# Signs by lane, and a later evacuation, in the residual quantizer of a fused scan and feed-forward kernel

**Trace summary.** The page is one execution under the profiler, slowest core; times in us unless marked ns, Lnnn a source line. Parts: engine busy times, 40 slices in busy tenths (PEclk is TensorE's granted clock), DMA queues, the critical chain, the costliest instruction groups (busy, mean ns, idle before and its releaser), DMA issues.

```text
span 8462.5 us, 47369 instructions; the slowest of 8 cores (8392.5 to 8462.5 us)
## 1 busy us (share of the span) xinstructions
PE 3376.7 (40%) x13138; PEld 1357.1 (16%) x13138; DVE 4176.8 (49%) x3305; ACT 2916.8 (34%) x2394; POOL 350.1 (4%) x663
## 2 busy tenths in 40 slices
PE   2101021120778777777776000152325050505076
PEld 0000000000333333333332000021102020202032
DVE  4754656657444444444445454544444544454411
ACT  3421221222444444444443333333333333333311
POOL 2011000000000000000000000000000000000000
PEclk7555555555988888888887555565656565757587
DMA  8995010011444433333332111121313141304132
GB/s 211 324 324 171 20 40 20 20 37 40 117 112 119 121 119 124 122 118 124 117 125 77 35 43 47 58 102 63 126 45 121 34 149 50 122 30 147 42 122 99
DMA packets 217445, 853.57 MB, mean 101 GB/s; under 512 B 34656, under 2 KB 34656, under 8 KB 159840
## 3 DMA queue, kind: packets, MB, share of 16 engines
q1 hardware_dynamic: 83376, 436.26, 15.2%
q0 software_dynamic: 78512, 313.60, 12.2%
q10 hardware_dynamic: 55296, 100.69, 3.9%
HBM read 694.24 MB, written 167.77 MB: 102 GB/s over the span
## 4 chain that ended last, share of the span: by engine, by line
DVE 44%; ACT 28%; DMA 11%; issue 6%; PE 6%; ACTq 1%; POOL 1%; DVEq 1%; POOLq 0%; SPq 0%
DVE zt L80 15%; ACT mq L80 12%; DMA ub<-u_sp 4%; DVE res L80 3%; DVE paby L80 3%; PE pout L1361 3%; ACT wqt L80 3%; ACT wqs L80 3%; DMA wmean<-wgvt 3%; DMA qo_sp<-qo_t 2%; DVE sg_t L80 2%; DVE gc_t L80 2%; DVE u_r L80 2%; DVE Mx L80 2%; ACT gc_t L80 2%
## 5 line engine op out<-in xcount | busy, mean ns | idle before, releaser
L1361 PE MATMUL pout<-q_r,qo_r 128*128 128x512 bf16 x4096 | 1022.8, 420 | 1679.6 <-ACT o_ts L80 856.0
L80 DVE SCALAR_TENSOR_TENSOR zt<-mq,zt 128x1024 f32<-128x1024 f32 x896 | 1097.8, 1225 | 1066.1 <-ACT mq L80 986.2
L1090 PE MATMUL pvg<-q,qwv 128*128 128x512 bf16 x4096 | 1066.1, 420 | 733.0 <-DVE u_r L80 573.0
L80 ACT ACTIVATE mq<-zt,pbh 128x2048 f32<-128x2048 f32 x448 | 896.6, 2001 | 1267.7 <-DVE zt L80 1267.7
L1095 PE MATMUL pvg<-q,qwg 128*128 128x512 bf16 x4096 | 940.6, 383 | 0.0
L1361 PEld LDWEIGHTS pout<-q_r,qo_r 128*128 128x128 bf16 x4096 | 431.3, 106 | 2275.2 <-issue 2094.1
L80 ACT ACT_TABLE_LOAD x81 | 103.9, 1283 | 1693.1 <-DVE q L80 404.3
L1090 PEld LDWEIGHTS pvg<-q,qwv 128*128 128x128 bf16 x4096 | 430.1, 106 | 1338.6 <-issue 981.3
L1095 PEld LDWEIGHTS pvg<-q,qwg 128*128 128x128 bf16 x4096 | 404.3, 99 | 494.1 <-issue 46.7
L1461 PE MATMUL pout<-o_ts,onesc 128*1 128x512 f32 x128 | 65.0, 673 | 883.4 <-DVE o_ts L80 883.4
L80 DVE SCALAR_TENSOR_TENSOR qo_t<-woqt,woqs 128x1024 bf16<-128x1024 f32 x128 | 156.8, 1225 | 438.0 <-DMA qo_sp<-qo_t 329.4
(11 more groups left out here) (149 smaller groups left out, 3610.3 us busy)
## 6 DMA issues: line engine op xcount, KB each, us to landing
wld<-wgvt SPq DMA_DIRECT2D x128, 1024.0 KB, 4.9
qo_r<-qo_sp SPq DMA_DIRECT2D x128, 1024.0 KB, 5.0
wmean<-wgvt SPq DMA_DIRECT2D x64, 1024.0 KB, 7.4
wmean<-wgvt POOLq DMA_DIRECT2D x64, 1024.0 KB, 10.9
wo_r<-woutT POOLq DMA_DIRECT2D x128, 512.0 KB, 5.3
u_sp<-u_r POOLq DMA_DIRECT2D x64, 1024.0 KB, 5.1
ub<-u_sp POOLq DMA_DIRECT2D x256, 256.0 KB, 4.3
wmean<-woutT SPq DMA_DIRECT2D x64, 512.0 KB, 12.6
```

Source lines behind the costliest of these rows:

```text
L80: r = f(*a, **kw)
L1090: t.matmul(pvg[:, 2 * q * TS:(2 * q + 1) * TS], qwv[:, r * 2048 + k * 128:r * 2048 + (k + 1) * 128], q1[:, (ts * DC + k) * TS:(ts * DC + k ...
L1361: last = t.matmul(pout[:, d * TS:(d + 1) * TS], qo_r[:, base + d * 128:base + (d + 1) * 128], rhs, start=(j == 0), stop=(j == HC - 1))
```

**Timings so far.**

| quantity | value |
|---|---|
| device time, median of 2 runs | 8424.19 us (8407.93 to 8440.44) |
| the profiled execution | 8464.09 us, span of its slowest core 8462.5 us |
| PE busy | 3376.7 us (40%) |
| DVE (VectorE) busy | 4176.8 us (49%) |
| ACT (ScalarE) busy | 2916.8 us (34%) |
| chain that ended last, shares by engine | DVE 44%, ACT 28%, DMA 11%, issue 6%, PE 6% |
| of it, DVE `zt` / ACT `mq` | 15% / 12% |
| DVE `zt` updates, 128x1024 f32 | x896, 1097.8 us busy, 1225 ns each |
| ACT `mq` signs, 128x2048 f32 | x448, 896.6 us busy, 2001 ns each |

**Reference program.**

```python
def _act_quant(x):                       # QB = 127
    scale = QB / jnp.maximum(jnp.max(jnp.abs(x), axis=-1, keepdims=True), EPS)
    return jnp.clip(jnp.round(x * scale), -QB - 1, QB) / scale
...
gv = _bitlinear(h, w_gv)                 # w_gv: 16384 x 2048, ternary weights
value, gate = jnp.split(gv, 2, axis=-1)
u = value * jax.nn.silu(gate)            # 2048 tokens x 8192
out = _bitlinear(u, w_out)               # quantizes u, ternary w_out: 2048 x 8192
return residual + out
```

**Change tried.** Every sign of a pair (2048 columns) is issued as two signs of one lane (1024 columns), each waiting only for its own lane's update, and VectorE's update of a lane waits only for that lane's sign. The final rounding copy to bf16 is split by lane too, each followed by its lane's store. ScalarE's count per pair goes from 9 to 18. The copy of the first half's result (`mid_cb`) is emitted ahead of pair 12 of 16, not pair 8, and the gate of the second half's matmuls moves with it.

```diff
+        INJ = 12
+
         def soff(p):
-            return 8 if (mid_cb is not None and p >= NP // 2) else 0
+            return 8 if (mid_cb is not None and p >= INJ) else 0
...
                 for k in range(8):
                     for lane in range(2):
                         c0, c1 = lane * 2 * TS, (lane + 1) * 2 * TS
-                        v.wait_ge(sA.h, ab + 9 * p + soff(p) + k + 1)
+                        v.wait_ge(sA.h, ab + 18 * p + soff(p) + 2 * k + lane + 1)
                         v.scalar_tensor_tensor(
...
             for p in range(NP):
-                if mid_cb is not None and p == NP // 2:
+                if mid_cb is not None and p == INJ:
                     mid_cb(sc)
                 for k in range(8):
-                    sc.wait_ge(sV.h, vb + 20 * p + (2 if k == 0 else 2 * k + 2))
-                    sc.activation(out=mq2[:, 0:4 * TS],
-                                  in_=(ub2 if k == 0 else zt2)[:, 0:4 * TS],
-                                  func=AF.Sign, bias=pbh[:])
-                sc.wait_ge(sV.h, vfin[(ts, 2 * p + 1)])
-                for u in (2 * p, 2 * p + 1):
+                    for lane in range(2):
+                        c0, c1 = lane * 2 * TS, (lane + 1) * 2 * TS
+                        sc.wait_ge(sV.h, vb + 20 * p
+                                   + (1 + lane if k == 0 else 2 * k + 1 + lane))
+                        sc.activation(out=mq2[:, c0:c1],
+                                      in_=(ub2 if k == 0 else zt2)[:, c0:c1],
+                                      func=AF.Sign, bias=pbh[:])
+                for lane in range(2):
+                    u = 2 * p + lane
+                    c0, c1 = lane * 2 * TS, (lane + 1) * 2 * TS
+                    sc.wait_ge(sV.h, vfin[(ts, u)])
                     pu = ((ts, u - 2) if u >= 2
                           else (ts - 1, u + HC // 2 - 2) if ts > 0 else None)
                     if pu is not None:
                         sc.wait_ge(*st_tok[pu])
-                sc.activation(out=q2c[:, 0:2048],
-                              in_=mq2[:, 0:4 * TS], func=AF.Copy, bias=-0.5)
-                for u in (2 * p, 2 * p + 1):
-                    lane = u % 2
+                    sc.activation(out=q2c[:, lane * 1024:(lane + 1) * 1024],
+                                  in_=mq2[:, c0:c1], func=AF.Copy, bias=-0.5)
                     st_tok[(ts, u)] = rQ2S.inc(lane, sc.dma_start(
...
-        dg1_gate = sA.n + (9 * (NP // 2) + 8 if ts + 1 < NTS else 8)
+        dg1_gate = sA.n + (18 * 12 + 8 if ts + 1 < NTS else 8)
```

More of the change, by code:

```diff
@@ L1303, in _ @@
                         in_=q2c[:, lane * 1024:(lane + 1) * 1024]))
-        assert sA.n == ab + 9 * NP + (8 if mid_cb is not None else 0)
+        assert sA.n == ab + 18 * NP + (8 if mid_cb is not None else 0)
     prev_next_ok = None
```

**Forecast.** The prediction took the slice stage as bound by a latency loop between ScalarE and VectorE. From 8424 us it took 1037 us for the pairs and added 36 us for the later injection: 7423 us, range 7340 to 7540 us.

**Outcome.** Run time went down by 11.8%.

The changed kernel takes 7433.9 us (median of 9 runs, 7426.8 to 7450.1) against 8431.9 us for the kernel before (median of 8 runs, 8407.9 to 8466.8): a ratio of 0.8819, 95% interval 0.8801 to 0.8837, or 998 us less. On another chip its ratio was 0.8852 (0.8818 to 0.8886). The forecast was 7423 us, within 7340 to 7540.

The account below looks back on a forecast made before the run.

Parts of the forecast that it names:

- Main cause: Slice stage: ScalarE and VectorE take turns in a 4.82 us step; working on separate lanes makes VectorE the limit.
- The step's size: Slice stage: VectorE's two updates with gaps, 2.80 us, set the step; 2.02 us saved a step.
- The half-width sign: ScalarE's sign of one lane: about 1.09 us, interpolated between 0.63 us for 512 columns and 2.00 us for 2048.
- the round trip of a lane: One lane's update and sign with gaps: 2.52 us, shorter than VectorE's two updates at 2.80 us.
- All of it on the chain: Pairs of all four slices follow each other on the chain, so 64 x 16.2 = 1037 us is removed.
- The load between pairs taken as unchanged: Between pairs: load, scaling and residual part stay exposed as before; a pair takes 32.3 us instead of 48.5.
- The price of the later injection: Second half of matmuls ends at 530 us, slice near 523; 12 us for each of three slices, 36 us.
- The 136 us in the sum: Second half of a slice's matmuls: starts at 394 us, takes 136 us, ends at 530 us.
- The rival: Slice stage: engines slow each other on the same buffers, step 5.26 us, 8685 us; slower by over 2%: 0.02.

Follow-up runs that it names:

- the lanes alone: The changed kernel with the injection put back from pair 12 to pair 8, so only the split by lane remains: 7468.1 us, ratio 0.8827.

**Why the prediction was right.**

**Main cause.** Right, and shown. The quantizer's step was a loop between two engines that took turns: a 2.00 us sign while VectorE idled, then two 1.23 us updates while ScalarE idled, 4.82 us in all. With the signs split by lane (one half of a pair's columns), each engine works on one lane while the other engine has the other, and a step lasts 2.79 us, which is VectorE's two updates with their gaps. Over the 64 pairs this gave 986 of the 1001 us by which the eight cores' average span fell between the two profiled executions. With the same half-width signs issued in turn, without the overlap, the kernel took 8743.6 us, 3.4% more than before; with the signs and the rounding copy by lane, but the copy of the product's first half (the injection) left ahead of pair 8, 7468.1 us, ratio 0.8827 with 0.4 points of noise to either side, which is the whole gain (0.8819). The Trainium skill says in "Trainium Architecture — The Big Picture", "What this means for kernel authors", that engines run in parallel unless a semaphore ties them; the trace agrees: VectorE's waits for signs in the last stage fell from 1149.7 to 28.1 us through other wait counts and narrower signs, with no arithmetic removed.

**The step's size.** Forecast 2.80 us, measured 2.79. The half-width sign was put at 1.09 us by interpolating between 512 and 2048 columns and is 1.15 us; the round trip of a lane, 1.23 + 0.10 + 1.15 + 0.10 = 2.58 us, still fits under 2.80, so the miss cost nothing. The 512-column figure, 0.63 us, came from an operation without a bias tile, and the signs have one. The Trainium skill, "ScalarE: Activation LUTs", "What ACT_TABLE_LOAD costs", gives about 93 ns for such a per-partition operand and 280 ns + 0.833 ns per column for the whole, which would be an estimated 1.13 us here; the trace has 1.15.

**All of it on the chain.** The forecast counted the saving of every pair of all four slices in full. Right: the slices follow one another, with only the epilogues between, and on the slowest cores gave 242, 237, 248 and 247 us.

**The load between pairs taken as unchanged.** This was the term of the sum with the largest miss. The forecast kept the load and the scaling between two pairs as they were and put the pair at 32.3 us, 16.2 less, so 1037 us in all. The pair takes 33.3 us in slice 0, and the four slices gave 986 us (averages over the eight cores): 51 us too much was forecast. The split copy issues a lane's store 0.75 us behind the first load, where it had come 2.98 us behind it, and the exposed loads of `u` grew from a median of 3.9 to 5.0 us. With the rounding copy whole again and the signs still by lane, loads were 3.8 us, the pair 32.4 us as forecast, and the four slices gave 1021 us. So about 35 of the 51 us go with the early store and the split copy (31 by the changed kernel's second execution), and the other 16 have no cause shown. With only the first lane's store moved, to 2.08 us behind the first load, loads were 4.4 us, the pair 33.0 us, and the four slices gave 1002 us: that is the store's part shown alone; the rest of the 35 came with the copy whole and the stores later still. The diff showed that the store moved; the forecast did not ask what it would meet.

**The price of the later injection.** The forecast let the second half of the product end at 530 us of a slice whose quantizer ends at 523, and took 12 us for each of three slices, 36 us. No such price shows. In the second profiled execution of the changed kernel the second half in slice 1 did end at 528 us, but by two misses that cancel (it started at 413 us, not 394, and took 115 us, not 136), and the quantizer ended only at 544, so that nothing waited for it. Averaged over the eight cores, slices 1 to 3 took 1837 and 1833 us in the changed kernel's two executions and 1845 us with the injection put back ahead of pair 8. The total times alone could not tell: 0.8827 with the injection put back has an interval of 35 us to either side. Nor could moving it in the kernel before (ratio 0.9977), where the slices are long and the second half ends in time either way.

The forecast's mechanism is there, though, when the product runs at a reduced clock. On the profiled core the second half ran 139 us in slice 1, at a granted clock of 0.81, and ended at 5751 us. SyncE issues the loads for the epilogue behind the last of the product's loads, here from 5738 us on, and VectorE waited for them:

```profile
5767.56 8.69 DVE L80 TENSOR_TENSOR o_ts<-o_ts,c2b 128x8192 f32<-128x8192 f32 x1 [17.02 <-DMA lbuf<-ln_sp]
```

Of these 17 us, 8.7 are there in any case, for ScalarE's eight copies of the product's result; so the wait cost 8 us here, and 3 us in slice 2 (11.90 us). In the second execution, where every second half took 112 to 116 us of matmul (the one of slice 1 at a clock of 0.98), the same loads were issued from 515 us of slice 1 on, not from 540, and VectorE waited 8.7 us at each of these epilogues. The 136 us in the sum were those of a core at a clock of 0.81; of 240 second halves with complete records in the eight profiled executions 202 took 112 to 118 us and 36 took 129 to 138.

**Why the sum still came out 11 us off.** The gain was forecast at 8424 - 7423 = 1001 us and measured at 8432 - 7434 = 998; the other 8 us of the 11 are the kernel before, whose median moved from 8424 to 8432 with more runs. That the gain was met within 3 us is luck: 51 us too much for the pairs, 36 us too much loss for the injection, and about 15 us that no term has, in stretches that the change doesn't touch (6 us ahead of the last stage and 8 us in the last product, averaged over the cores). The last product depends on the clock. On the slowest cores of the two executions it differed by 22.8 us, nearly all in its second half (windows of PE in the last half: us, PE busy ... granted clock, DMA share, GB/s), before and then after:

```profile
8230.00:8365.00 135.00, 134.24 (x512) 55.53 (x512) 0.00 (x0) 0.63 (x1) 0.00 (x0) 0.82 0.40 140
```

```profile
7232.00:7345.00 113.00, 112.43 (x512) 50.48 (x512) 0.00 (x0) 0.24 (x2) 0.00 (x0) 0.98 0.49 161
```

The precision of the total is better than that of its terms.

**The rival.** The forecast's strongest way to a slower kernel was that the two engines slow each other on the same buffers, 8685 us. It did not happen: updates are 1225 ns before and after, and signs of 1024 columns 1150 ns beside VectorE and 1147 in turn with it. The only kernel near that time, at 8743.6 us, is the one without overlap.

**What to carry to other kernels.**

Where two engines alternate on one tile and the trace shows each idle for the other's duration, split the tile and let each wait for its own half: the step goes from the sum of both to the slower engine's share (here from 4.82 to 2.79 us), even if two narrow instructions take longer than the wide one (here 2.30 against 2.00 us). Splitting without separate waits only costs, here 0.44 us a step. When a split also moves a store, look at which exposed load it now meets; price an instruction from a row with the same operands; and look at the granted clock of several cores before taking a product's time from one.

**What the runs showed of the hardware.**

- A 256 KB load on the exposed path lengthened from 3.8 to 5.0 us (medians) as a 256 KB store from another queue was issued 0.75 us behind the pair's first load instead of 2.98 us, with the 16 DMA engines busy only 19% of that slice (60 GB/s). With the signs in turn they were busy 12% (39 GB/s), and loads with a store 0.75 us behind the first were as long, 5.1 us. With that store alone moved, to 2.08 us behind the first load, the median was 4.4 us.
- VectorE and ScalarE working at once on two halves of the same buffers did not slow each other: 1225 ns an update alone and together, 1147 and 1150 ns a sign.
- The same 512 matmuls took 112 to 118 us or 129 to 138 us, at a granted clock of 0.98 or 0.82 of the 2.4 GHz level in the stretches above. It differs between cores of one die in one execution: with the lanes alone, the last half took 135 us on cores 4 and 5 and 113 us on cores 6 and 7. The Trainium skill, "TensorE: Matmul & The Clock Gate", Part 1, tells of a peak-current limiter that takes a whole die to 13/16 of the clock; the level of 0.82 agrees, the whole die does not. Since the last product is exposed, a half of it at the lower clock costs about 22 us (134.24 against 112.43).
